# Maxima of an attention kernel copied by ScalarE and repeated by VectorE, rows normalised on VectorE, shared PSUM bank used in another order

**Profiler page.** The page is one execution under the profiler, slowest core; times in us unless marked ns, Lnnn a source line. Parts: engine busy times, 40 slices in busy tenths (PEclk is TensorE's granted clock), DMA queues, the critical chain, the costliest instruction groups (busy, mean ns, idle before and its releaser), DMA issues.

```text
span 622.3 us, 11786 instructions
## 1 busy us (share of the span) xinstructions
PE 553.3 (89%) x4161; PEld 311.7 (50%) x4161; DVE 455.5 (73%) x1290; ACT 371.9 (60%) x682; POOL 126.1 (20%) x296
## 2 busy tenths in 40 slices
PE   4975887878888999999999999997999999999994
PEld 3753665656565455444545445464444444444441
DVE  2979776567667987878878888776558677776754
ACT  2542876667678788888888888885242242243220
POOL 1553133343334422202112020220010000000000
PEclk9986999789799999999999999999999999999998
DMA  8888868786532215152442508500431522513410
GB/s 188 202 191 176 204 147 184 178 182 162 151 68 66 48 32 113 41 115 58 85 94 47 116 18 135 128 11 6 171 108 57 183 71 77 163 53 106 152 35 17
DMA packets 45228, 67.43 MB, mean 108 GB/s; under 512 B 6450, under 2 KB 32218, under 8 KB 42458
## 3 DMA queue, kind: packets, MB, share of 16 engines
q1 hardware_dynamic: 42898, 62.55, 41.6%
q0 software_dynamic: 1280, 3.67, 2.0%
q10 hardware_dynamic: 992, 0.46, 0.3%
HBM read 55.39 MB, written 11.27 MB: 107 GB/s over the span
## 4 chain that ended last, share of the span: by engine, by line
PE 40%; issue 29%; ACT 12%; DMA 9%; DVE 6%; POOL 3%; SPq 0%; POOLq 0%; DVEq 0%; ACTq 0%
PE banks L774 12%; PE banks L755 8%; ACT q_region L1080 8%; PE banks L738 7%; DMA qc_d<-qc_parts 6%; PE banks L790 2%; ACT p_region L1069 2%; DMA qks_d<-kc_region 2%; ACT o_t L1075 1%; PE banks L800 1%; PE banks L784 1%; PE banks L758 1%; PE banks L812 1%; DMA kc_region<-in_ctx 1%; PE banks L795 1%
## 5 line engine op out<-in xcount | busy, mean ns | idle before, releaser
L1069 ACT ACTIVATE p_region<-banks 128x512 f32<-128x512 f32 (+1 forms) x384 | 193.2, 565 | 42.7 <-PE banks L758 21.0
L1243 DVE TENSOR_REDUCE row_max<-banks 128x1 f32<-128x512 f32 x256 | 160.5, 682 | 26.8 <-PE banks L738 22.7
L1238 DVE CUSTOM_DVE_ANT_0 banks<-banks,mask_qk 128x256 f32<-128x256 f32 (+1 forms) x256 | 84.8, 385 | 39.9 <-PE banks L738 37.5
L755 PE MATMUL banks<-q_region,kc_region 128*128 128x256 bf16 x512 | 96.8, 272 | 5.2 <-ACT p_region L1069 4.3
L1136 ACT ACTIVATE kc_region<-banks 128x512 f32<-128x512 f32 x64 | 38.2, 597 | 103.7 <-PE banks L967 103.6
L738 PE MATMUL banks<-kc_region,q_region 96*128 96x512 bf16 x256 | 97.4, 381 | 0.7 <-DVE row_max L1243 0.7
L1080 ACT CAST q_region<-banks 32x1024 bf16<-32x1024 f32 x64 | 64.3, 1004 | 25.0 <-PE banks L784 24.1
L1424 DVE TENSOR_TENSOR kc_region<-kc_region,banks 128x512 f32<-128x512 f32 x64 | 43.9, 687 | 43.5 <-PE banks L970 31.8
L755 PEld LDWEIGHTS banks<-q_region,kc_region 128*128 128x128 bf16 x512 | 48.3, 98 | 41.4 <-ACT p_region L1069 13.1
L774 PE MATMUL banks<-p_region,v_cross 128*9 128x256 f32 x1024 | 67.5, 382 | 0.0
L955 PE MATMUL banks<-kc_region,ks_region 128*128 128x512 f32 x128 | 65.3, 593 | 0.0
(11 more groups left out here) (149 smaller groups left out, 768.7 us busy)
## 6 DMA issues: line engine op xcount, KB each, us to landing
kc_region<-wt_d SPq DMA_DIRECT2D x128, 128.0 KB, 2.9
kc_region<-kc_d SPq DMA_DIRECT2D x24, 384.0 KB
q_region<-qks_d SPq DMA_DIRECT2D x72, 64.0 KB
ks_region<-qks_d SPq DMA_DIRECT2D x24, 192.0 KB
q_region<-qc_d SPq DMA_DIRECT2D x72, 64.0 KB
qks_d<-kc_region SPq DMA_DIRECT2D x16, 192.0 KB, 5.7
kc_d<-prep_region SPq DMA_DIRECT2D x8, 384.0 KB, 8.6
kc_region<-in_k_plain SPq DMA_DIRECT2D x3, 896.0 KB
```

The source lines that it names most:

```text
L755: mm = nc.tensor.matmul(bank[:, at:at + qs], k_stack[:, n, h, kt * P:(kt + 1) * P], q_stack[:, n, h, 0:qs], start=True, stop=not k.masked)
L1069: nc.scalar.activation(probs[k.name][:, g % 2, h % G, at:at + size], pass2_bank(x, fill)[:, 0:size], ACT.Exp).then_inc(s.p_ready, 1)
L1238: red = nc.vector.tensor_tensor_reduce(out=scores, in0=scores, in1=mask_qk[:].rearrange("p n k -> p (n k)")[:, 0:keys], scale=-1.0, scalar ...
L1243: red = nc.vector.tensor_reduce(row_max[:, j, h:h + 1], pass1_bank(x, fill)[:, at:at + keys], AX_X, ALU.max, negate=True)
```

**Starting point.**

- median of three: 622.93 us (618.21 to 623.01)
- the profiled execution's own time: 624.08 us
- its span in the trace: 622.3 us
- busy in the span: TensorE 553.3 us, VectorE 455.5, ScalarE 371.9, GpSimd 126.1
- self stage, 100 to 125 us: busy of 25 us: TensorE 19.98, VectorE 14.59, ScalarE 16.08, GpSimd 8.21; granted clock 0.86, DMA share 0.81
- self stage, 175 to 200 us: TensorE 21.24, VectorE 18.49, ScalarE 19.70, GpSimd 11.39; granted clock 1.00, DMA share 0.37
- cross stage, 250 to 275 us: TensorE 24.09, VectorE 20.47, ScalarE 21.49, GpSimd 4.36; granted clock 1.00, DMA share 0.34
- chain that ended last: TensorE 40%, issue 29%, ScalarE 12%, DMA 9%, VectorE 6%, GpSimd 3%

**Task.**

```python
def _layernorm(x, axis=-1, eps=1e-05):
    m = jnp.mean(x, axis=axis, keepdims=True)
    v = jnp.var(x, axis=axis, keepdims=True)
    return (x - m) / jnp.sqrt(v + eps)
...
        attn = jnp.einsum('bhqd,bhkd->bhqk', q, k) * scale
        attn = attn + _build_alibi_bias(H, T)
        attn = jax.nn.softmax(attn, axis=-1)
        out = jnp.einsum('bhqk,bhkd->bhqd', attn, v)
        out = out.transpose(0, 2, 1, 3).reshape(B, T, D)
        return out @ W_out
...
    x = _layernorm(x + _L0_attn_ref(x, L0_attn_W_qkv, L0_attn_W_out), axis=-1)
    x = _layernorm(x + _L0_xattn_ref(x, ctx_1024, ctx_1024, ...), axis=-1)
    x = _layernorm(x + _L0_ffn_ref(x, ...), axis=-1)
```

**Patch.** ScalarE copies the turned maxima once (`copy_max`, 32 x 256) into a new SBUF tile `max_rows`; VectorE repeats them over four heads into the query stack (`spread_max`, 32 x 1024, bf16 to bf16) one step later. The shared bank is free after ScalarE's copy. GpSimd computes only the reciprocal root; VectorE normalises the rows at step 10. The rows are turned at step 11 (was 14) and the query projected at step 12 (was 15), ahead of the next batch's maxima at step 13. ScalarE writes only `qc`; GpSimd makes the first bf16 part itself, from step 13 (was 15). The wait for the query store moves from the normalisation to that split.

```diff
-            def norm_rows(x):
+            def row_rstd(x):
                 s, f = sems[x.kind.name], x.b
                 pool.wait_ge(s.var_ready, f + 1)
-                nc.gpsimd.tensor_scalar(ln_neg_mean[:].unsqueeze(2), ln_mv[:, :, 0:1], -1.0, 0.0, ALU.mult, ALU.add)
                 nc.gpsimd.tensor_scalar(ln_var[:, 0:NQT].unsqueeze(2), ln_mv[:, :, 1:2], EPS, 1.0, ALU.add, ALU.mult)\
                     .then_inc(s.rstd_step, 1)
-                pool.wait_ge(s.rstd_step, 2 * f + 1)
+                pool.wait_ge(s.rstd_step, f + 1)
                 nc.gpsimd.tensor_tensor(ln_rstd[:, 0:NQT], ln_var[:, 0:NQT], neg_half[:, 0:NQT], ALU.pow)\
-                    .then_inc(s.rstd_step, 1)
-                pool.wait_ge(s.rstd_step, 2 * f + 2)
-
-                if x.kind.masked:
-                    after(pool, s.x_turned, f)
-                    after(pool, s.qc_stored, 16 * f)
-                else:
-                    after(pool, s.x_stored, 16 * f)
-                for j in range(NQT):
-                    last = nc.gpsimd.tensor_scalar(x_new[:, j], ln_sum[:, j], ln_neg_mean[:, j:j + 1], ln_rstd[:, j:j + 1],
-                                                   ALU.add, ALU.mult)
-                last.then_inc(s.x_ready, 1)
...
             def split_query(x):
                 s, f = sems["self"], x.b
 
+                after(pool, s.qc_stored, 16 * f)
                 pool.wait_ge(s.qc_ready, f + 2)
+                nc.gpsimd.tensor_tensor(qc_parts[:, 0], qc[:], zeros[:], ALU.add).then_inc(s.qc_step, 1)
+                pool.wait_ge(s.qc_step, f * 3 + 1)
                 nc.gpsimd.tensor_tensor(qc_rest[:], qc[:], qc_parts[:, 0], ALU.subtract).then_inc(s.qc_step, 1)
-                pool.wait_ge(s.qc_step, f * 2 + 1)
+                pool.wait_ge(s.qc_step, f * 3 + 2)
                 nc.gpsimd.tensor_tensor(qc_parts[:, 1], qc_rest[:], zeros[:], ALU.add).then_inc(s.qc_step, 1)
-                pool.wait_ge(s.qc_step, f * 2 + 2)
+                pool.wait_ge(s.qc_step, f * 3 + 3)
                 nc.gpsimd.tensor_tensor(qc_parts[:, 2], qc_rest[:], qc_parts[:, 1], ALU.subtract).then_inc(s.qc_split, 1)
...
-                        if t == 10:
-                            norm_rows(fin)
+                        if t == 8:
+                            row_rstd(fin)
                         elif t == 11:
                             store_rows(fin)
-                        elif t == 15 and fin.kind.masked:
+                        elif t == 13 and fin.kind.masked:
...
                 if t == 1:
 
-                    pe.wait_ge(max_put, now.maxima_put(0))
-                    if now.kind.masked:
-                        after(pe, sems["self"].qc_ready, now.b)
-                    else:
-                        pe.wait_ge(sems["self"].qc_ready, B if now.first else B + 1)
+                    pe.wait_ge(max_copied, now.maxima_put(0))
                     turn_max(now, 1)
                 elif t == 3 and fin:
                     pe.wait_ge(s.ot_ready, fin.b * NG + NG)
-                    pe.wait_ge(max_put, now.maxima_put(1))
+                    pe.wait_ge(max_copied, now.maxima_put(1))
                     turn_outputs(fin, 0)
                 elif t == 4 and fin:
                     pe.wait_ge(s.att_ready, fin.b * NQT + 1)
@@ -836,10 +823,10 @@
                     if fin:
                         pe.wait_ge(s.att_ready, fin.b * NQT + NQT)
                     else:
-                        pe.wait_ge(max_put, now.maxima_put(1))
+                        pe.wait_ge(max_copied, now.maxima_put(1))
                     turn_max(now, 2)
                 elif t == 6 and fin:
-                    pe.wait_ge(max_put, now.maxima_put(2))
+                    pe.wait_ge(max_copied, now.maxima_put(2))
                     turn_att(fin)
                 elif t == 7 and fin:
                     pe.wait_ge(s.att_t_ready, fin.b + 1)
@@ -848,17 +835,19 @@
                     if fin:
                         pe.wait_ge(s.y_added, fin.b + 1)
                     else:
-                        pe.wait_ge(max_put, now.maxima_put(2))
+                        pe.wait_ge(max_copied, now.maxima_put(2))
                     turn_max(now, 3)
-                elif t == 13 and nxt:
-                    pe.wait_ge(max_put, now.maxima_put(3))
-                    turn_max(nxt, 0)
-                elif t == 14 and fin and fin.kind.masked:
-                    pe.wait_ge(max_put, nxt.maxima_put(0))
+                elif t == 11 and fin and fin.kind.masked:
+                    pe.wait_ge(max_copied, now.maxima_put(3))
                     turn_x(fin)
-                elif t == 15 and fin and fin.kind.masked:
+                elif t == 12 and fin and fin.kind.masked:
                     pe.wait_ge(s.xt_ready, fin.b + 1)
                     cross_q(fin)
+                elif t == 13 and nxt:
+                    pe.wait_ge(max_copied, now.maxima_put(3))
+                    if fin and fin.kind.masked:
+                        pe.wait_ge(s.qc_ready, fin.b + 2)
+                    turn_max(nxt, 0)
...
-            def put_max(x, g):
+            def copy_max(x, g):
 
                 act.wait_ge(sems[x.kind.name].max_turned, x.b * NG + (g + 1))
-                nc.scalar.copy(q_stack[SEL0:P, x.n, G * g:G * g + G],
-                               misc[SEL0:P, 0:S].unsqueeze(1).broadcast_to([SELN, G, S])).then_inc(max_put, 1)
+                after(act, max_put, x.maxima_put(g) - 1)
+                nc.scalar.copy(max_rows[SEL0:P], misc[SEL0:P, 0:S]).then_inc(max_copied, 1)
...
-                nc.scalar.activation(qc_parts[:, 0], misc[:, 0:S], ACT.Identity, bias=bq_col[:], scale=SCALE)
+                after(act, sems["self"].qc_split, x.b)
                 nc.scalar.activation(qc[:], misc[:, 0:S], ACT.Identity, bias=bq_col[:], scale=SCALE)\
...
-                        put_max(now, t // G + 1)
+                        copy_max(now, t // G + 1)
                     elif t == 6 and fin:
                         copy_att(fin)
                     elif t == 13 and nxt:
-                        put_max(nxt, 0)
-                    elif t == 14 and fin and fin.kind.masked:
+                        copy_max(nxt, 0)
+                    elif t == 11 and fin and fin.kind.masked:
                         act.wait_ge(sems["self"].x_turned, fin.b + 1)
                         nc.scalar.copy(xn_t[:], misc[:, 0:S]).then_inc(sems["self"].xt_ready, 1)
-                    elif t == 15 and fin and fin.kind.masked:
+                    elif t == 12 and fin and fin.kind.masked:
...
+            def spread_max(x, g):
+
+                dve.wait_ge(max_copied, x.maxima_put(g))
+                nc.vector.tensor_copy(q_stack[SEL0:P, x.n, G * g:G * g + G],
+                                      max_rows[SEL0:P].unsqueeze(1).broadcast_to([SELN, G, S])).then_inc(max_put, 1)
...
                     mean_and_variance(ln_mv, ln_stats, NQT, Chain(dve, s.ln_step, f + 1), s.var_ready)
+                elif t == 10:
+                    dve.wait_ge(s.rstd_ready, f + 1)
+                    if x.kind.masked:
+                        after(dve, s.x_turned, f)
+                        after(dve, s.res_ready, f)
+                    else:
+                        if x.first:
+                            dve.wait_ge(sems["self"].x_turned, B)
+                            dve.wait_ge(sems["self"].res_ready, B)
+                        after(dve, s.x_stored, 16 * f)
+                    for j in range(NQT):
+                        last = nc.vector.tensor_scalar(x_new[:, j], ln_sum[:, j], ln_mv[:, j, 0:1], ln_rstd[:, j:j + 1],
+                                                       ALU.subtract, ALU.mult)
+                    last.then_inc(s.x_ready, 1)
...
+                    if t in (2, 6, 10):
+                        spread_max(now, t // G + 1)
+                    elif t == 14 and nxt:
+                        spread_max(nxt, 0)
```

More of the change, by code:

```diff
@@ L229, in decoder_layer @@
         neg_max = sb("neg_max", [P, NQT, P], BF16)
+        max_rows = sb("max_rows", [P, S], BF16)
         o_t = sb("o_t", [P, NG, S])
@@ L236, in decoder_layer @@
         ln_mv = sb("ln_mv", [P, NQT, 2])
-        ln_neg_mean = sb("ln_neg_mean", [P, NQT])
         ln_var = sb("ln_var", [P, NBT])
@@ L293, in __init__ @@
                 self.y_full, self.y_added = s("y_full"), s("y_added")
-                self.var_ready, self.rstd_step, self.sum_read = s("var_ready"), s("rstd_step"), s("sum_read")
+                self.var_ready, self.rstd_step, self.rstd_ready = s("var_ready"), s("rstd_step"), s("rstd_ready")
                 self.ln_step, self.x_ready, self.x_stored = s("ln_step"), s("x_ready"), s("x_stored")
@@ L306, in decoder_layer @@
         alibi_loaded, plain_loaded = [sem(f"alibi_loaded{n}") for n in range(NBUF)], sem("plain_loaded")
-        max_put = sem("max_put")
+        max_copied, max_put = sem("max_copied"), sem("max_put")
         wt_turned, wt_read = sem("wt_turned"), sem("wt_read")
@@ L584, in split_max @@
```

(28 more changed lines are left out.)

**Forecast.** TensorE was taken to bound the sixteen attention batches, with most room in the self stage. The terms -12 - 6 + 8 + 2 sum to -8 us, giving 615 us, 606 to 622 in 8 of 10 cases.

**After the run.** Slower: a run takes 1.4% more time than it did.

The kernel became slower: 630.45 us (median of four, 628.51 to 636.7) against 622.97 us, a recorded ratio of 1.0145 with a 95% interval of 1.0094 to 1.0197 (the two medians alone give 1.012). The forecast was 615 us.

What follows compares the result with a forecast made beforehand.

Steps and rivals of the forecast that it cites:

- 12 us of TensorE's waits for ScalarE would go: Self stage, shared bank: the narrower copy takes some 0.6 us off each of 21 TensorE waits, about 12 us.
- The new copy: ScalarE's copy of the maxima: a quarter of the width, so about 0.4 us where the old one took 1.0 us.
- VectorE would give 2 us of that back: New waits on VectorE, counted in the sum as 2 us added.
- The copy itself: VectorE's repeated copy: taken at 0.4 to 0.8 us, costing VectorE about 2.5 us a batch.
- VectorE has room in the cross stage and TensorE wins nothing there: Cross stage: VectorE has room for the repeated copy, ScalarE gets relief, TensorE wins at most a few us, counted 0.
- moving the store's wait wins 6 us: Self stage: with the query store gating only the next split, about 5 us go, perhaps 1 more from the granted clock.
- the early turn of the rows costs 8 us of stalls: Rows turned at step 11, not 14: TensorE stalls about 1 us at step 11 or 12 in eight self batches.
- TensorE's wait for GpSimd's maxima, 4.8 us in three batches: Self stage: TensorE stands 4.8 us behind GpSimd, which holds the normalised rows for the query store; about 5 us go.
- The rival that the prediction named: Early turn exposes statistics to x_new, VectorE's copies lag in cross stage: 2 us every batch, 634 us; slower by over 1%: 0.12.

**Why the prediction was wrong.**

The main cause of the slowdown is the place of the query's split in GpSimd's queue. The change let GpSimd split the query two steps earlier and gave it a fourth operation, so that the maxima of four heads of the next batch, which TensorE turns into the shared bank, stood behind four operations and a store. TensorE waited 1.9 us for them in each of six self batches, 11.4 us in all. With the split put back behind the maxima, and nothing else, the wait is gone, the self period falls from 20.43 to 18.15 us and the kernel takes 623.7 us instead of 630.5, the time of before. With one operation fewer in that queue the wait shrinks from 1.90 to 1.14 us and the kernel takes 626.4 us. The wait cost more than its length, as the granted clock fell behind five of the six waits.

That explains why the kernel is slower than before. Why it is not faster, as was forecast, has a second part: the divided copy of the maxima (ScalarE once, VectorE repeating it) gains, 619.0 us when it is the only change, and with the rows normalised by VectorE on top and the store's wait moved this gain is gone, 625.6 us.

Point by point:

- That 12 us of TensorE's waits for ScalarE would go: they went, 14.2 us to 1.6 at the three places that were counted. The new copy takes 0.37 us, as forecast (0.4).
- That VectorE would give 2 us of that back: this term was mis-sized. The wait for the maxima in the query stack was 3.8 us for ScalarE before, and is 12.4 us for VectorE, 8.6 us more. With the divided copy alone it was already 9.0 us. The copy itself was priced rightly at 0.4 to 0.8 us (0.45 on average). What left ScalarE and what came to VectorE are together still a gain: the divided copy alone made the kernel 0.6% faster, 619.0 us, where 622.3 to 623.6 us are the medians of before.
- That VectorE has room in the cross stage and TensorE wins nothing there: the sum was right (26.57 us a batch for 26.53), the account was not. The divided copy wins 0.5 us a batch, to 26.01, and the normalisation on VectorE loses 0.55 again: with both, the early turn left out, the period was 26.56 us. The same step costs 1.1 us a batch in the self stage, 16.98 to 18.07 us.
- That moving the store's wait wins 6 us: wrong. Alone it left the kernel at 622.8 us. The 4.8 us behind the store went, and waits of 6.5 us, 1.3 before, stood at step 8 of the self batches, where the program waits for the next batch's loads (that these loads end them is read from the program, not shown).
- That the early turn of the rows costs 8 us of stalls: the stall was there, 5.0 us at the turn itself (0.83 us in a batch), but as a term of the time it was put too high. With the split put back behind the maxima, the steady self period is 18.15 us with the rows turned at step 11 and 18.07 us in a kernel that turns them at step 14, about 0.1 us a batch. What cost was not the step of the turn but who normalises the rows (1.1 us a batch, above).
- The step that failed in the sum is the one that is not there: GpSimd's own queue. The forecast took TensorE's wait for GpSimd's maxima, 4.8 us in three batches, as one that goes once the store gates only the next split, and put the earlier split at nothing; the wait became 11.4 us in six. GpSimd was named only as the engine that is relieved. The four operations of the split, at 0.7 us each and with a gap between them, were to be laid out against step 15.

The rival that the prediction named, rows turned early and VectorE behind in the cross stage, 634 us, was off too: the direction came true by another way, the cross stage kept its 26.57 us, and the loss lay up to the end of the self stage, whose steady period grew by 2.7 us.

**What to carry to other kernels.**

When work moves earlier on an engine that is mostly idle, write down the order of its queue and ask what stands behind the block now and who waits for that: a busy share of 18% says nothing about it, and nor does one of 7.6 us in 20.4. Where several waits lie on one path, a wait that ends ahead of a later one (here the one at step 8) is worth only the distance to it. A wait seen on an engine is not yet its price: the turn of the rows shows one of 0.8 us a batch, and the kernel that turns them later has a period only 0.1 us shorter. A change of several parts wants each part timed: this one held a gain of 0.6%, a part worth nothing alone, and a loss larger than both.

**What the runs showed of the hardware.**

The granted clock fell after the wait of 1.9 us. The same stretch of a self batch, from the turn of the maxima behind that wait to the next such turn, holds 50 matmuls in the changed kernel and in the one with three operations, in the rows of span, busy us and instructions of each engine, clock, DMA share and GB/s. After 1.90 us of waiting (changed kernel):

```profile
179.50:184.80 5.30, 5.30 (x50) 4.27 (x50) 4.20 (x21) 2.33 (x5) 0.39 (x2) 0.68 0.40 80
```

After 1.14 us of waiting (three operations):

```profile
195.82:200.62 4.80, 4.02 (x50) 2.96 (x50) 4.06 (x21) 2.28 (x5) 0.39 (x2) 1.00 0.50 108
```

A group of four turns in it took 1.06 us at 181.16 in the changed kernel and 0.61 us with three operations. So TensorE ran part of the stretch at the lower of its levels (1.2 GHz of 2.4), and the wait cost 0.5 us more than its own length: with the 0.76 us of shorter waiting this is 1.26 of the 1.33 us between the two periods. It also makes TensorE look busier, 5.30 us for the same 50 matmuls that took 4.02. The clock fell in this way behind five of the six waits of 1.9 us, and behind none of the six of 1.1 us.

The repeated copy of 1,024 bf16 columns took 423 ns at the median and up to 777 ns. Those at 175.07 and 195.51 took 0.64 us and started during an operation of GpSimd's split; those at 171.08, 180.78 and 186.08, with GpSimd idle, took 0.42 us. That one is the cause of the other was not tested.

```profile
L1239 DVE COPY q_region<-max_rows x64: 422/423/777, 60.8 to 426.1; 32x1024 bf16<-32x1024 bf16 x64
```

The Trainium skill, "VectorE: DVE Perf Modes", section on the perf-mode tier table, has bf16 copies within SBUF in the 4x mode; with the fixed part of about 150 cycles from its section on the errata and its clock of 0.96 GHz that is an estimate of (1024 / 4 + 150) / 0.96 = 423 ns. This trace agrees, with a median of 423 ns, with a source that is repeated over four heads.
